# Score operands of two attentions laid out through HBM, and heads scored in pairs

### What does this kernel compute?

```python
# first attention, x = emb[V], 16 heads, hd = 16
qh = x.reshape(B, S, num_heads, hd)
scores = jnp.einsum('bqhd,bkhd->bhqk', qh, qh) / jnp.sqrt(jnp.float32(hd))
attn = jax.nn.softmax(scores, axis=-1)
ctx = jnp.einsum('bhqk,bkhd->bqhd', attn, qh).reshape(B, S, D)
x1 = _layernorm(x + ctx @ w_o, gamma1, beta1)
h = _layernorm(x1 + jax.nn.relu(x1 @ w1 + b1) @ w2 + b2, gamma2, beta2)
# second attention, on _layernorm(h)
Q = (x @ WQ + bQ).reshape(b, s, h, dh).transpose(0, 2, 1, 3)
K = (x @ WK + bK).reshape(b, s, h, dh).transpose(0, 2, 1, 3)
scores = jnp.einsum('bhqd,bhkd->bhqk', Q, K) / scale
scores = jnp.where(causal, scores, jnp.float32(-100000.0))
A = jax.nn.softmax(scores, axis=-1)
...
# then the experts: argmax of the gates, relu(tokens @ W1 + b1) @ W2 + b2
```

### What does the change do?

- The transposes of `xq_parts` and `k_parts` and the ScalarE and VectorE copies into `KS` and `QS` are gone. The rows of x (reordered by GpSimd and transposed once) and the projections (made with features on the partitions) are split into `high` and `low`, stored to a scratch in HBM (`split_dram`, two stores per operand), and read back as `QS` and `KS` by 16 DMAs per attention and sequence, in two halves of 8.
- `KS` keeps zeros, written once, in the rows of the other head.
- Two heads go through the ring and through the second scoring together: banks 0 and 1 hold the two heads of one pair, banks 2 and 3 likewise. The next pair waits for both maxima (or both exponentials) of the pair before it. The transposes of the maxima use bank 0 and wait for the same; the ring has 12 places instead of 20.
- The causal masks of a bank are added by one matmul over 256 columns instead of two over 128.

```diff
-RING = [("S", 0), ("S", 1), ("S", 2), ("S", 3), ("S", 4), ("S", 5), ("M", 0), ("S", 6), ("S", 7), ("S", 8), ("S", 9),
-        ("M", 1), ("S", 10), ("S", 11), ("S", 12), ("S", 13), ("M", 2), ("S", 14), ("S", 15), ("M", 3)]
-RING_SLOT = [*range(19), 20]
-TURNED_SLOT = [7, 8, 9, 10, 12, 13, 14, 15, 17, 18, 19, 20, 21, 22, 23, 24]
+RING = [("S", 0), ("S", 1), ("S", 2), ("M", 0), ("S", 3), ("S", 4), ("M", 1), ("S", 5), ("S", 6), ("M", 2), ("S", 7),
+        ("M", 3)]
+RING_SLOT = [0, 2, 4, 6, 7, 9, 11, 12, 14, 16, 17, 20]
+TURNED_SLOT = [8, 10, 13, 15, 18, 20, 23, 25]
...
+    OPERANDS = ("x", "q", "k")
+    Q_SIDE = {"tok": "x", "att": "q"}
+    K_SIDE = {"tok": "x", "att": "k"}
+    split_dram = {o: nc.dram_tensor(f"split_{o}", [2, 2, HD, NB, S], F32).ap() for o in OPERANDS}
...
+            def part(o, i, lag):
+                for level, (tile, ready) in enumerate(((high[o], high_ready[o]), (low[o], low_ready[o]))):
+                    after_apart(sp, ready, count(i, lag, 1, 1))
+                    sp.dma_start(split_dram[o][level].rearrange("r d b q -> (d b) r q"), tile[:].bitcast(F32)
+                                 ).then_inc(parted[o], DMA)
+
+            def stack(s, i, lag):
+                for half in range(2):
+                    b0, b1 = half * NB // 2, (half + 1) * NB // 2
+                    for r in range(2):
+                        for level in range(2):
+                            rows = slice(r * 64 + level * 32, r * 64 + level * 32 + 32)
+                            src = split_dram[Q_SIDE[s]][level, r, :, b0:b1, :].rearrange("d (a b) q -> d a (b q)", a=1)
+                            sp.dma_start(QS[s][rows, b0:b1, :].rearrange("p b q -> p (b q)").bitcast(F32),
+                                         src.to_broadcast([HD, 2, (b1 - b0) * S])).then_inc(stacked[s][half], DMA)
+                    if half == 0 and s == "att":
+                        after_apart(sp, parted["k"], count(i, lag, PARTED, PARTED))
+                    for r in range(2):
+                        for level in range(2):
+                            rows = slice(r * 64 + level * 32, r * 64 + level * 32 + 32)
+                            src = split_dram[K_SIDE[s]][:, r, :, b0:b1, :].rearrange("l d b q -> d l (b q)")
+                            sp.dma_start(KS[s][rows, r, b0:b1, :].rearrange("p b q -> p (b q)").bitcast(F32), src
+                                         ).then_inc(stacked[s][half], DMA)
+
+            sp.wait_ge(pool_const, 13)
+            part("x", 0, 0)
+            sp.wait_ge(parted["x"], PARTED)
+            stack("tok", 0, 0)
+
             def iteration(i, on):
-                if on[2]:
-                    after(sp, h2_ready, count(i, 2, 1, 1))
+                tok, att, routed = on
+                if routed:
+                    after_apart(sp, h2_ready, count(i, 2, 1, 1))
                     sp.dma_start(out_rows[:, bass.ds(count(i, 2, T, 0), T), :], h2row[:, :, 0:D]).then_inc(out_stored, DMA)
+                if att:
+                    part("q", i, 1)
+                    part("k", i, 1)
+                    after_apart(sp, parted["q"], count(i, 1, PARTED, PARTED))
+                    if routed:
+                        after_apart(sp, scores, run_count("att", i - 1, NB, NB))
+                    stack("att", i, 1)
+                if tok:
+                    part("x", i + 1, 0)
+                    after_apart(sp, parted["x"], count(i, 0, PARTED, 2 * PARTED))
+                    after_apart(sp, scores, run_count("tok", i, NB, NB))
+                    stack("tok", i + 1, 0)
...
+            def order(i):
+                after_apart(pool, gathered, count(i, 0, T * DMA, T * DMA))
+                after_apart(pool, x_turned, count(i, 0, 1, 0))
+                pool.tensor_copy(xp[:].rearrange("p t (r d j) -> p (t r) d j", r=2, d=HD),
+                                 xg[:].rearrange("p t (r j d) -> p (t r) d j", r=2, d=HD)).then_inc(x_ordered, 1)
...
-                    act.activation(negmaxT[0:4, RING[place][1], 0:width], bank[place % 2][0:4, 0:width],
+                    act.activation(negmaxT[:, RING[place][1], 0:width], bank[0][:, 0:width],
                                    ACT.Copy).then_inc(negT_ready, 1)
                 if n in TURNED_SLOT:
-                    h = TURNED_SLOT.index(n)
-                    g, r = h // 4, h % 4
-                    after(act, scores, run_count(s, i, H, h + 1))
+                    b = TURNED_SLOT.index(n)
+                    g = b // 2
+                    after(act, scores, run_count(s, i, NB, b + 1))
                     after(act, ctx_done, run_count(s, i, G, g - 1))
                     a = 0 if s == "tok" else P
-                    act.activation(prob[:, g % 2, r, a:], bank[2 + h % 2][:, a:], ACT.Exp,
-                                   scale=SCALE).then_inc(probs, 1)
+                    for r in range(2):
+                        act.activation(prob[:, g % 2, 2 * (b % 2) + r, a:], bank[2 + r][:, a:], ACT.Exp,
+                                       scale=SCALE).then_inc(probs, 1)
...
-            def stack(s, i, m, k):
-                after(act, turned[s], count(i, 0, 2 * G, m + 1))
-                b = 2 * (m // 2)
-                src = bank[k].rearrange("p (b q) -> p b q", b=2)
-                for r in range(2):
-                    ins = act.activation(KS[s][:, b:b + 2, r, :], src, ACT.Copy, scale=headmask[:, r:r + 1])
-                ins.then_inc(stacked[s][0], 1)
...
+            def split_x(i):
+                after(act, x_turned, count(i, 0, 1, 1))
+                after(act, parted["x"], count(i, 0, PARTED, 0))
+                leave(high["x"][:], 7).then_inc(high_ready["x"], 1)
+
+            def split(o, bias, k, i, who):
+                after(act, who, count(i, 1, 1, 1))
+                after(act, parted[o], count(i, 1, PARTED, 0))
+                for r in range(2):
+                    ins = act.activation(high[o][:, r, :], bank[k][:, r * S:(r + 1) * S], ACT.Identity,
+                                         bias=bias[:, r:r + 1])
+                ins.then_inc(high_ready[o], 1)
...
-                h = index
-                if s == "tok":
-                    src, dst = bank[n % 2].rearrange("p (t k) -> p t k", t=T), blockmax[:, 0:T, h]
-                else:
-                    src, dst = bank[n % 2][:, 0:3 * P].rearrange("p (b k) -> p b k", b=3), blockmax[:, :, h]
-                dve.tensor_reduce(dst, src, AX_X, ALU.max).then_inc(maxed, 1)
-                if h % 4 == 3:
-                    after(dve, maxed, run_count(s, i, H, h + 1))
-                    heads = slice(h - 3, h + 1)
+                for r in range(2):
+                    h = 2 * index + r
+                    if s == "tok":
+                        src, dst = bank[r].rearrange("p (t k) -> p t k", t=T), blockmax[:, 0:T, h]
+                    else:
+                        src, dst = bank[r][:, P:].rearrange("p (b k) -> p b k", b=3), blockmax[:, :, h]
+                    dve.tensor_reduce(dst, src, AX_X, ALU.max).then_inc(maxed, 1)
+                if index % 2:
+                    g = index // 2
+                    after(dve, maxed, run_count(s, i, H, 4 * g + 4))
+                    heads = slice(4 * g, 4 * g + 4)
                     if s == "att":
-                        link(dve.tensor_tensor(blockmax[:, 1, heads], blockmax[:, 1, heads],
-                                               blockmax[:, 2, heads], ALU.max))
-                    dve.tensor_scalar(negmax[:, :, heads], blockmax[:, 0:T, heads], -1.0, None,
-                                      ALU.mult).then_inc(neg_ready, 1)
+                        link(dve.tensor_tensor(blockmax[:, 1, heads], blockmax[:, 0, heads],
+                                               blockmax[:, 1, heads], ALU.max))
+                    for t in range(T):
+                        block = t if s == "tok" else 2 - t
+                        ins = dve.tensor_scalar(negmax[:, t, g, :, 0:2],
+                                                blockmax[:, block, heads].rearrange("p (j r) -> p r j", r=2), -1.0, None,
+                                                ALU.mult)
+                    ins.then_inc(neg_ready, 1)
...
+            def split_x(i):
+                after(dve, high_ready["x"], count(i, 0, 1, 1))
+                after(dve, parted["x"], count(i, 0, PARTED, 0))
+                dve.tensor_tensor(low["x"][:], bank[7].rearrange("p (c q) -> p c q", c=C2),
+                                  high["x"][:].bitcast(F32), ALU.subtract).then_inc(low_ready["x"], 1)
+
+            def split(o, bias, k, i):
+                after(dve, high_ready[o], count(i, 1, 1, 1))
+                after(dve, parted[o], count(i, 1, PARTED, 0))
+                for r in range(2):
+                    ins = dve.scalar_tensor_tensor(out=low[o][:, r, :], in0=bank[k][:, r * S:(r + 1) * S],
+                                                   scalar=bias[:, r:r + 1], in1=high[o][:, r, :].bitcast(F32),
```

(147 more changed lines are left out.)

169 lines of the change are left out of this document (58 added, 111 removed).

### Where does the old version spend its time?

The page is one execution under the profiler, slowest core; times in us unless marked ns, Lnnn a source line. Parts: engine busy times, 40 slices in busy tenths (PEclk is TensorE's granted clock), DMA queues, the critical chain, the costliest instruction groups (busy, mean ns, idle before and its releaser), DMA issues.

```text
span 1696.6 us, 33064 instructions
## 1 busy us (share of the span) xinstructions
PE 1458.6 (86%) x10193; PEld 1136.4 (67%) x10193; DVE 855.8 (50%) x2276; ACT 742.9 (44%) x1484; POOL 369.7 (22%) x1184
## 2 busy tenths in 40 slices
PE   1779898989998989898989898989898683999898
PEld 1567676777676767676867676767677562566565
DVE  1445565655556565656565656665656352122121
ACT  1436363636364645455554545454546241211211
POOL 2121121313131312222222222213122211011011
PEclk9989999999999999999999999999999876999999
DMA  8000000000000000000000000000000202222420
GB/s 210 8 7 4 11 8 13 11 8 11 6 7 6 8 6 8 6 7 6 8 6 8 6 7 6 8 6 14 0 14 0 60 1 81 71 80 67 143 72 1
DMA packets 39952, 42.83 MB, mean 25 GB/s; under 512 B 13781, under 2 KB 34769, under 8 KB 39920
## 3 DMA queue, kind: packets, MB, share of 16 engines
q1 hardware_dynamic: 34176, 30.69, 6.2%
q0 software_dynamic: 5744, 11.73, 2.7%
HBM read 30.95 MB, written 16.91 MB: 28 GB/s over the span
## 4 chain that ended last, share of the span: by engine, by line
PE 54%; issue 13%; POOL 11%; DVE 10%; DMA 4%; ACT 4%; POOLq 2%; SPq 2%; ACTq 0%; DVEq 0%
PE bank L1208 7%; PE bank L997 7%; PE bank L1252 7%; PE bank L1110 7%; PE bank L1065 4%; PE bank L1080 4%; PE bank L1037 3%; PE bank L1016 3%; DMA scaled<-in_L_ffn_b_dram 3%; PE bank L1055 2%; DVE stats L732 2%; POOL corr L471 2%; POOL corr L473 2%; PE bank L990 2%; POOL corr L472 2%
## 5 line engine op out<-in xcount | busy, mean ns | idle before, releaser
L756 DVE TENSOR_REDUCE blockmax<-bank 128x2 f32<-128x512 f32 (+1 forms) x512 | 313.6, 622 | 221.6 <-PE bank L1037 117.4
L575 ACT ACTIVATE prob<-bank 128x512 f32<-128x512 f32 (+1 forms) x512 | 274.3, 543 | 298.3 <-PE bank L1065 146.8
L1037 PE MATMUL bank<-KS_tok,QS_tok 128*128 128x256 f32 x512 | 128.0, 339 | 56.2 <-DVE blockmax L756 55.1
L1037 PE MATMUL bank<-KS_att,QS_att 128*128 128x128 f32 (+1 forms) x512 | 145.5, 346 | 5.5 <-DVE blockmax L756 5.5
L1037 PEld LDWEIGHTS bank<-KS_tok,QS_tok 128*128 128x128 f32 x512 | 83.3, 201 | 90.0 <-DVE blockmax L756 70.8
L689 ACT ACTIVATE hid<-bank,mb_sb 128x512 f32<-128x512 f32 x64 | 44.0, 687 | 206.0 <-PE bank L1240 206.0
L1016 PE MATMUL bank<-identr,xq_parts 128*128 128x128 f32 x800 | 105.4, 257 | 31.8 <-ACT xq_parts L614 21.9
L1208 PE MATMUL bank<-feats,w_sb 128*128 128x256 f32 x512 | 127.1, 392 | 1.1 <-ACT feats L672 1.1
L567 ACT ACTIVATE negmaxT<-bank 4x256 fp32r<-4x256 f32 (+1 forms) x128 | 53.2, 415 | 169.1 <-PE bank L1045 169.1
L1110 PE MATMUL bank<-w_sb,hid 128*128 128x256 f32 x512 | 121.3, 380 | 1.0 <-issue 1.0
L1058 PE MATMUL bank<-negmaxT,identr 128*128 128x512 f32 x256 | 119.1, 465 | 2.8 <-ACT negmaxT L567 0.9
(11 more groups left out here) (198 smaller groups left out, 2739.1 us busy)
## 6 DMA issues: line engine op xcount, KB each, us to landing
w_sb<-in_L_ffn_W_dram SPq DMA_DIRECT2D x8, 1024.0 KB, 6.9
expert_slots<-h1b POOLq DMA_DIRECT2D x1, 4160.0 KB, 19.3
xe<-expert_slots SPq DMA_DIRECT2D x8, 520.0 KB, 3.8
out_dram<-h2row SPq DMA_DIRECT2D x16, 256.0 KB, 2.1
feats<-in_L_ffn_W_dram SPq DMA_DIRECT2D x4, 1024.0 KB, 5.9
mw<-in_L_ffn_W_dram SPq DMA_DIRECT2D x4, 1024.0 KB, 8.7
w_sb<-in_L_tok_w_dram SPq DMA_DIRECT2D x2, 1024.0 KB, 12.4
scaled<-in_L_ffn_b_dram SPq DMA_DIRECT2D x8, 128.0 KB, 7.5
```

What stands on the lines that cost most here:

```text
L575: act.activation(prob[:, g % 2, r, a:], bank[2 + h % 2][:, a:], ACT.Exp, scale=SCALE).then_inc(probs, 1)
L756: dve.tensor_reduce(dst, src, AX_X, ALU.max).then_inc(maxed, 1)
L1037: ins = pe.matmul(tile[:, col:col + keys], QS[s][:, h // 2, t * P:(t + 1) * P], KS[s][:, h // 2, h % 2, 0:keys], start=True, stop=not causal)
```

### What were the times without the change?

| | |
|---|---|
| device time, median of 3 (range) | 1698.87 us (1696.86 to 1701.6) |
| span of the profiled execution | 1696.6 us |
| PE busy | 1458.6 us (86%), 10193 matmul instructions |
| DVE busy | 855.8 us (50%) |
| ACT busy | 742.9 us (44%) |
| POOL busy | 369.7 us (22%) |
| DMA | 42.83 MB, mean 25 GB/s |
| window 700 to 1350 us | PE busy 587.15 of 650 us, granted clock 0.98, DMA share 0.03 |

### What did the forecast say?

The loop is bound by TensorE, in order, busy 587 of 650 us, so added waits are paid in full. 1699 - 80 (transposes) + 80 (pairs) + 64 (stall) = 1763 us; predicted 1760, 8 in 10 between 1680 and 1835.

### What happened to the run time?

Run time went up by 4.8%.

The changed kernel takes 1778.37 us (median of 4 runs, 1776.35 to 1782.01) against 1698.09 us of the kernel before in the same comparison: a ratio of 1.0478, 95% interval [1.0456, 1.05]. It is 80 us slower.

What follows compares the result with a forecast made beforehand.

Steps and rivals of the forecast that it cites:

- The pairs: Both attentions, no second pair of banks: TensorE waits 9 us per sequence against 4 us now, plus 80 us in all.
- The masks: Causal masks of a bank: merging them leaves their columns as they are, counted as nothing.
- The stall for the causal operands: First causal scores: TensorE arrives near 713.5, last load about 717.5; a stall of 4 us per sequence, 64 us.
- The transposes: TensorE's removed transposes of parts: 16 groups per sequence, one of x comes back; saves about 5 us, 80 us over 16 sequences.
- The start, and the turns at both ends: Before the steady loop: the start changes by a few us; the tok operands have over 20 us and hide.
- The sum: Whole kernel: 1699 - 80 (transposes) + 80 (pairs) + 64 (stall) = 1763 us.
- The other side: Matmuls fill pair waits, loads land in time (plus 1 us per sequence each): about 1650 us; faster by over 0.3%: 0.19.

### Why was the prediction right, and where its terms missed?

The forecast was 1760 us, between 1680 and 1835, and slower with a chance of 0.77; the kernel took 1778.37 us, 80 us more than the 1698.09 us of before. The main cause was in the forecast: the change takes transposes off TensorE, which is worth 43 to 47 us, and pays for them with two waits that are worth more. Six kernels show it, each with or without one part (the kernels in pairs also have the masks of 256 columns):

| | one head per bank | heads in pairs |
|---|---|---|
| operands by transposes (the first is the kernel before) | 1698 us | 1762 us |
| operands through HBM (the second is the changed kernel) | 1760 us | 1778 us |
| the same, but the causal loads issued early, from other data | 1650 us | 1719 us |

- **The pairs.** Claimed: heads in pairs without a second pair of banks cost 5 us of waiting per sequence, 80 us in all. Shown, with the size nearly right on the waits and too large on the total. TensorE's waits for maxima, negated maxima and exponentials rose from 4.3 to 10.2 us per turn, and to 9.0 us with pairing alone. Pairing alone on the old layout cost 64.5 us (1761.92 against 1697.39 us); pairing where nothing waits for loads cost 68.7 us (1718.87 against 1650.19 us). Not all of that is in the steady turns, where one turn with pairing alone took 2.9 us more (41.8 us over 15 turns): the stretch from the first scores to the first projection of Q, which has no other stage to fill the waits, took 12.0 us more and the one from the last projection of Q to the experts 9.8 us more. Only in the changed kernel does pairing look cheap, 18.5 us (1778.37 against 1759.89 us), since part of its waits is spent while the loads are on their way anyway: with pairs the wait for the loads is 2.65 us per turn and not 4.6, and the clock that the stall costs 0.9 us and not 2.9.
- **The masks.** Claimed: merging them leaves their columns as they are, so nothing. With pairs and merged masks TensorE was busy 1.0 us less per turn on the old layout (74.0 against 75.0 us) and 1.7 us less on the new one where nothing waits for loads (68.7 against 70.4 us). This is part of why the pairs cost less than their waits; whether it comes from the masks or from the order of a pair's matmuls no run separates.
- **The stall for the causal operands.** Claimed: 4 us per sequence, 64 us. Asking for these operands early took 59.5 us off the changed kernel (1718.87 us), and 109.7 us off the one with unpaired heads (1759.89 to 1650.19 us). The total was near, its composition was not. In the changed kernel a steady turn lost 3.4 us by the stall: 2.65 us of waiting and 0.9 us of slower matmuls, less 0.2 us that other waits grew without the stall; the last sequence lost 7.3 us. The clock was left out of the forecast. The wait is shorter than the 4 us claimed as TensorE came later: the forecast had it at the first causal scores 6.8 us after the start of the projection of K; it was there after 7.3 us with unpaired heads and after 9.3 us with pairs, since the forecast left its own pair waits out here. The trip of the operands was reckoned short as well, 10.8 us from the start of that projection, with only 0.6 us left for the last load to land; it took 11.9 us, 2.2 us of them from the end of the last issue to the scores. Behind the stall the granted clock was 0.52, the 1.2 GHz level, for 3.4 us, where TensorE had stood 2.58 us with a wait of 1.27 us shortly before. The pairs cost clock too: over the 13 steady turns the mean was 0.98 before, 0.96 with pairing alone and 0.97 in the changed kernel with early loads, against 0.96 in the changed kernel. The Trainium skill, in "TensorE: Matmul & The Clock Gate", section "HAM oscillation — how this bites in real kernels", describes the same pattern, a wait for a DMA after which the next matmuls run at half the clock each time; the trace agrees, with 16 matmuls at 1.94 us instead of 1.07.
- **The transposes.** Claimed: 5 us per sequence, 80 us. TensorE's busy time per turn fell from 75.0 to 70.4 us with the layout alone and no stall, and a turn from 82.46 to 78.59 us. Over the whole execution that was 47.2 us, not 80. Fifteen turns gave 56.6 us and not 75, as 0.7 us of the 4.6 per turn went into longer idle time (8.2 against 7.5 us), and this kernel began its first scores 15 us late (57.32 against 42.45 us): a cost of the layout too, and one that the forecast did not charge.
- **The start, and the turns at both ends.** Claimed: "the start changes by a few us". This step missed. The first scores came 14.1 us later, because the two stores of x landed late beside a fill of 4160 KB; with the fill issued after the loads the kernel took 1766.22 us, 12.2 us less. The stretch from the first scores to the first projection of Q took 8.4 us more: 12.0 us more with pairing alone, 6.1 us less with the layout alone. The stretch from the last projection of Q to the experts took 12.4 us more; its stall for the loads was 8.2 us, and with early loads it was 7.3 us shorter.
- **The sum.** Claimed +80 for pairs, +64 for the stall, -80 for transposes: +64. Measured in the loop: per steady turn 5.4 us less work (4.6 from the layout, 1.7 from pairs with merged masks, less 0.9 of clock behind the stall), 5.9 us more pair waits, 2.65 us more for the loads, 0.4 us less for others, together +2.8 us, so 42.3 us over 15 turns and not 64. The 35 us of start, first and last turn make up for it. That the total lay within 18 us of the forecast is in part luck: these two errors were opposite.
- **The other side.** The case in which the removed transposes win was put at about 1650 us. The kernel that has neither the pairs' added waits nor the stall, with unpaired heads and early loads, took 1650.19 us. Its condition, waits of 1 us each, was not met by the changed kernel. That the two figures meet to the microsecond is luck: the forecast had 80 us of transposes less 32 us of waits and no late start, the kernel gained 56.6 us over 15 turns and some 5 us at both ends of the loop, and lost 15 us by its late start.

That the waits of the pairs and of the loads overlap was first missed in the experiments too: adding up the parts gave 1685 us for unpaired heads with the HBM layout, and that kernel took 1759.89 us. The earlier TensorE reaches the causal scores, the longer it stands there (4.6 us of waiting per turn instead of 2.65), and the more of its clock it loses (0.94 over the steady turns, against 0.96 with pairs and 0.98 before).

How the time of the trip divides (issue, store, landing) was read from the timeline; no kernel was run with fewer or larger loads. That other matmuls could fill the pairs' waits was not tried either.

### What carries over to other kernels?

When a transpose on the busy engine is replaced by a trip through HBM, reckon the trip's time from the last producer to the first consumer, in issue slots too, and compare it with the time in which the engine will now arrive, after all that you took away from between; removing more work there lengthens the stall instead of the gain. Grouping two units of work does not save a wait but takes away the second buffer that hid it: count the banks before you pair. Costs that land on the same wait don't add, so a part should be judged with the other wait present and absent.

### What did the runs show of the hardware that was not expected?

- One load of 128 KB held the queue of SyncE for 0.62 us (four in 2.48 us), so 16 of them took 10 us of issue alone. The Trainium skill, in "DMA: Bandwidth & Descriptors", section "Issuing engines are not separate DMA queues", calls the time to initiate a DMA usually small relative to the DMA itself; here it was 0.62 us beside 2.9 us from issue to landing, and over eight loads 5 us, more than one load's landing.
- Two stores of 256 KB, which land in 2.1 and 2.2 us in the loop, took until 46.05 us from 30.26 and 31.07 us beside a fill of 4160 KB that another engine had issued at 27.65 us. The same section says that DMAs of all engines run on the same 16 DMA engines and interleave; the trace agrees that they share them, but the small stores got no visible preference: they were done only about when the fill was, which took 19.2 us.
- In the kernel with unpaired heads the granted clock was 0.57 from 753.0 to 757.0 us, behind a wait of 4.44 us, and 0.69 from 776.45 to 782.0 us behind one of only 1.66 us:

```profile
753.00:757.00 4.00, 3.97 (x28) 2.41 (x28) 0.95 (x2) 1.36 (x3) 1.26 (x3) 0.57 0.68 213
...
776.45:782.00 5.55, 5.55 (x38) 4.08 (x38) 2.75 (x11) 2.48 (x6) 4.06 (x8) 0.69 0.63 206
```

  In the changed kernel a wait of 2.48 us that ended at 832.12 us had no fall behind it: the granted clock of the next 4 us was 1.00. So the length of one wait alone does not tell whether the clock falls; the traces leave the rule open.
